# A two-stream decoder kernel: masked keys written from PSUM, context keys projected ahead of the norm, and norms in wide instructions

## What was changed

1. In the causal attention ScalarE writes the four masked key copies of a group straight from PSUM, as in the other attentions; the dense tile, VectorE's masking and their semaphore are gone.
2. In both cross attentions the key and value projections, the keys' bias, split, select and stacking are placed beside the norm ahead of them; the transposes of x and the query projection follow.
3. A layernorm's last step was four instructions (subtract the mean, multiply) on 128 columns after the reciprocal root arrived; now one instruction of 512 columns subtracts the mean before it arrives and one multiplies after it. The unit norm is cut in the same way.
4. The interleaving strings of all engines are new, since steps were added, removed and moved.

```diff
@@ ORDER_OF: all five strings are replaced
...
@@ class Attention
+        self.context = kind.startswith("cross")
+        self.norm = {"cross 0": "norm 1", "cross 1": "norm 4"}.get(name)
@@ place_select
+        if self.context and i % 2 == 0:
+            return at(self.norm, 0.55 + 0.03 * i)
@@ tensor: attention
-                            pe.wait_ge(w.turned_out, turn_no(a.round, "x 1"))
-                        else:
-                            pe.wait_ge(w.turned_out, turn_no(a.round, "x 4"))
                         mm(bank[1][:, 0:a.nk], a.wk, src[:, 0:a.nk], start=True, stop=True).then_inc(w.projected, 1)
-                        yield at(f"{a.name} select")
-                        mm(bank[0], a.wq, w.x_T[:, :], start=True, stop=True).then_inc(w.projected, 1)
+                        if not a.context:
+                            mm(bank[0], a.wq, w.x_T[:, :], start=True, stop=True).then_inc(w.projected, 1)
...
                     for where, what, n in a.start():
+                        if a.context and (what, n) == ("select", 1):
+                            yield from turn_x(w, a.round, between, a.past("stacked") + NG)
+                            yield at(f"{a.name} select", 0.2)
+                            pe.wait_ge(w.turned_out, turn_no(a.round, f"x {between}"))
+                            mm(bank[0], a.wq, w.x_T[:, :], start=True, stop=True).then_inc(w.projected, 1)
@@ scalar: attention, stack_rows
-                        if keys and a.kind == "causal":
-
-                            copy(w.k_dense[0:ST, G, :], w.bank[a.bank_of("select", i)][0:ST, :]).then_inc(w.stacked, 1)
-                            return
...
+                    if a.context:
+                        for G in range(NG):
+                            yield a.place_select(2 * G)
+                            stack_rows(2 * G)
+                        yield at(a.norm, 0.85)
+                        take(w, a.round, w.x_T[:, :], w.bank[0], f"x {between}")
@@ vector: attention, causal
-                        for G in range(NG):
-
-                            yield a.place_select(2 * G)
-                            dve.wait_ge(w.stacked, a.past("stacked") + 2 * G + 1)
-                            for g in range(GH):
-                                last = V.tensor_scalar(w.k_st[0:ST, G, g, 0:a.nk], w.k_dense[0:ST, G, 0:a.nk],
-                                                       colmask[0:ST, g:g + 1], None, ALU.mult)
-                            last.then_inc(w.k_masked, 1)
-                            if G == 1:
-                                states()
+                        yield a.place_select(2)
+                        states()
@@ vector: layernorm
-                def layernorm(w, npow, phase, dst):
+                def layernorm(w, npow, phase, dst, beside=None):
                     statistics(w)
-                    yield from rsqrt(w, npow, phase, w.mv[:, :, 1], LN_EPS)
-                    for i in range(NT):
-                        last = V.tensor_scalar(dst[:, i, 0:D], w.r[:, i, :], w.mv[:, i, 0:1],
-                                               w.rstd[:, (npow[0] - 1) % NORMS, i:i + 1], ALU.subtract, ALU.mult)
-                    return last
+                    wide = lambda a: a.unsqueeze(2).to_broadcast([P, NT, D])
+
+                    def centre():
+                        link(V.tensor_tensor(w.r[:, :, :], w.r[:, :, :], wide(w.mv[:, :, 0]), ALU.subtract))
+                        if beside is not None:
+                            beside()
+
+                    yield from rsqrt(w, npow, phase, w.mv[:, :, 1], LN_EPS, then=centre)
+                    return V.tensor_tensor(dst[:, :, 0:D], w.r[:, :, :], wide(w.rstd[:, (npow[0] - 1) % NORMS, :]), ALU.mult)
@@ vector: new_x
+                        def new_x(phase, next_one=None):
+                            def context():
+                                split(w, next_one, 0)
+                                values(w, next_one)
+
+                            last = yield from layernorm(w, npow, phase, w.x, context if next_one else None)
```

More of the change, by code:

```diff
@@ L312 @@
+        "1113112211311111212132321118181145"
     ),
     "vector": (
[L314 to L317, removed]
@@ L759, in turn, with attention @@
                     last.then_inc(w.turned, 1)
-                def attention(w, a):
+                def attention(w, a, between=None):
                     bank = w.bank
@@ L764, in attention @@
                     if a.expert is None:
-                        yield at(f"{a.name} select")
+                        opening = at(a.norm, 0.05) if a.context else at(f"{a.name} select")
+                        yield opening
                         if a.name == "lin":
@@ L807, in take_bank @@
                                 pe.wait_ge(w.hidden_out, NT * ((TOPK + 1) * b.round + b.expert + 1) + m + 1)
+                            elif held == "select":
+                                pe.wait_ge(w.stacked, b.past("stacked") + b.nth_select(m))
                             else:
@@ L1138, in batch @@
                         yield from attention(w, lin)
-                        yield from turn_x(w, it, 1)
-                        yield from attention(w, cross0)
+                        yield from attention(w, cross0, 1)
                         yield at("unit norm", 0.8)
@@ L1277, in batch @@
                                 last.then_inc(w.linear_done, 1)
-                        yield from turn_x(w, it, 4)
                         if it == 0:
-                            yield at("cross 1 select")
+                            yield at("norm 4", 0.02)
                             pe.wait_ge(built, BUILT["mask biases"])
-                        yield from attention(w, cross1)
+                        yield from attention(w, cross1, 4)
                         yield at("norm 5", 0.75)
@@ L1309, in take, with attention @@
                     copy(dst, bank).then_inc(w.turned_out, 1)
[L1311 to L1322, removed]
+                def attention(w, a, between=None):
                     def stack_rows(i):
                         G, keys = i // 2, i % 2 == 0
-                        act.wait_ge(w.selected, a.past("selected") + i + 1)
-                        if keys and a.kind == "causal":
-                            copy(w.k_dense[0:ST, G, :], w.bank[a.bank_of("select", i)][0:ST, :]).then_inc(w.stacked, 1)
-                            return
+                        act.wait_ge(w.selected, a.past("selected") + a.nth_select(i))
                         if not keys:
@@ L1337, in stack_rows @@
                         last.then_inc(w.stacked, 1)
+                    k_bank, q_bank = (1, 0) if a.expert is None else [a.bank_of("project", i) for i in range(2)]
+                    yield at(a.norm, 0.1) if a.context else at(f"{a.name} select", 0.05 if a.expert else 0)
+                    act.wait_ge(w.projected, a.past("projected") + 1)
+                    actv(w.k_full[:, 0:a.nk], w.bank[k_bank][:, 0:a.nk], ACT.Identity, bias=a.bk,
+                         scale=a.k_scale).then_inc(w.biased, 1)
+                    if a.context:
+                        for G in range(NG):
[3 more added lines that the diff above has]
+                        take(w, a.round, w.x_T[:, :], w.bank[0], f"x {between}")
+                    yield at(f"{a.name} select", 0.15 if a.expert else 0)
+                    act.wait_ge(w.projected, a.past("projected") + (3 if a.context else 2))
+                    if a.expert is not None:
+                        act.wait_ge(w.e_bias, a.nth + 1)
+                    actv(w.q_full, w.bank[q_bank], ACT.Identity, bias=a.bq, scale=a.scale).then_inc(w.biased, 1)
                     def weights(G, tile):
@@ L1360, in attention @@
                     for i in range(2 * NG):
-                        if i not in a.late:
+                        if i not in a.late and not (a.context and i % 2 == 0):
                             yield a.place_select(i)
@@ L1417, in batch @@
                         yield from attention(w, lin)
-                        yield at("norm 1", 0.8)
-                        take(w, it, w.x_T[:, :], w.bank[0], "x 1")
-                        yield from attention(w, cross0)
+                        yield from attention(w, cross0, 1)
                         yield at("unit norm", 0.8)
@@ L1463, in batch @@
                         take(w, it, w.kx_T[:, :], w.bank[2], "kx")
-                        yield at("norm 4", 0.8)
-                        take(w, it, w.x_T[:, :], w.bank[0], "x 4")
-                        yield from attention(w, cross1)
+                        yield from attention(w, cross1, 4)
                         yield at("norm 5", 0.8)
@@ L1491, in link, with split @@
                     dve.wait_ge(dve_step, step[0])
+                def split(w, a, i):
+                    full, hi, lo, n = ((w.k_full, w.k_hi, w.k_lo, a.nk), (w.q_full, w.q_hi, w.q_lo, S))[i]
```

(54 more changed lines are left out.)

112 lines of the change are left out of this document (47 added, 65 removed).

## The computation

```python
# layer 0
x = _layernorm(x + causal_linear_attention(x))       # q, k = relu(.) + 1e-6; out = num / den, cumulative over tokens
x = _layernorm(x + cross_attention(x, ctx_1024))     # keys and values from ctx alone, queries from x
x = x + soft_slot_mlp(rms_norm(x))                   # dispatch and combine weights, gelu MLP on 512 slots
# layer 1
...
x = _layernorm(x + linear_feature_attention(x))
x = _layernorm(x + cross_attention(x, ctx_1024))
x = _layernorm(top-2-of-4 expert encoder layers(x))  # each: softmax self-attention, layernorm, relu MLP, layernorm

def _layernorm(x, axis=-1, eps=1e-05):
    m = jnp.mean(x, axis=axis, keepdims=True)
    v = jnp.var(x, axis=axis, keepdims=True)
    return (x - m) / jnp.sqrt(v + eps)
```

## Where the time went without the edit

| | before |
|---|---|
| profiled execution | 1350.98 us |
| its span | 1349.2 us |
| PE busy | 1196.7 us (89%) |
| DVE (VectorE) busy | 928.2 us (69%) |
| ACT (ScalarE) busy | 718.5 us (53%) |
| POOL (GpSimd) busy | 87.7 us (6%) |
| mean granted TensorE clock | 0.944 of full |
| chain that ended last | PE 61%, DVE 25%, ACT 10%, issue 3% |

### Profiler output for the unedited kernel

The page is one execution under the profiler, slowest core; times in us unless marked ns, Lnnn a source line. Parts: engine busy times, 40 slices in busy tenths (PEclk is TensorE's granted clock), DMA queues, the critical chain, the costliest instruction groups (busy, mean ns, idle before and its releaser), DMA issues.

```text
span 1349.2 us, 20097 instructions
## 1 busy us (share of the span) xinstructions
PE 1196.7 (89%) x7518; PEld 572.9 (42%) x7518; DVE 928.2 (69%) x2481; ACT 718.5 (53%) x1360; POOL 87.7 (6%) x85
## 2 busy tenths in 40 slices
PE   6979898889979999998878889989998899999895
PEld 3743355544432333443355435554543223343333
DVE  7887641557488788787488873455665887787946
ACT  2346334325457787766424544314444577877582
POOL 1010000100000000001111000010000000000002
PEclk9999998879979999999899999998898899999998
DMA  8000000000110000010101000000002000000100
GB/s 214 2 1 1 1 1 0 1 0 1 38 54 0 1 1 1 1 30 30 28 1 29 1 1 1 1 1 0 1 1 66 25 1 1 0 1 0 48 12 16
DMA packets 16088, 20.80 MB, mean 15 GB/s; under 512 B 4153, under 2 KB 11965, under 8 KB 15977
## 3 DMA queue, kind: packets, MB, share of 16 engines
q1 hardware_dynamic: 15993, 19.53, 5.1%
HBM read 18.45 MB, written 1.05 MB: 14 GB/s over the span
## 4 chain that ended last, share of the span: by engine, by line
PE 61%; DVE 25%; ACT 10%; issue 3%; DMA 1%; POOL 0%; SPq 0%; POOLq 0%; DVEq 0%; ACTq 0%
PE psum L888 7%; PE psum L971 7%; DVE neg_max L1567 6%; PE psum L850 5%; ACT k_st L1335 5%; PE psum L948 4%; PE psum L979 2%; PE psum L856 2%; DVE stats L1667 2%; PE psum L758 2%; ACT pt L1352 2%; PE psum L1061 2%; PE psum L1070 2%; PE psum L839 1%; PE psum L1268 1%
## 5 line engine op out<-in xcount | busy, mean ns | idle before, releaser
L1567 DVE TENSOR_REDUCE neg_max<-psum 128x1 f32<-128x512 f32 x512 | 326.8, 683 | 63.7 <-PE psum L850 60.8
L1352 ACT ACTIVATE pt<-psum 128x512 f32<-128x512 f32 x512 | 280.2, 608 | 118.7 <-PE psum L888 116.6
L888 PE MATMUL psum<-q_st,k_st 104*128 104x512 f16 (+1 forms) x640 | 229.9, 389 | 25.6 <-DVE neg_max L1567 11.5
L850 PE MATMUL psum<-k_st,q_st 96*128 96x512 f16 x512 | 188.0, 399 | 20.0 <-ACT k_st L1335 6.1
L1571 DVE TENSOR_REDUCE neg_max<-psum 128x2 f32<-128x320 f32 x256 | 115.9, 484 | 42.8 <-PE psum L859 31.3
L971 PE MATMUL psum<-pt,v 128*32 128x512 f32 x1024 | 139.6, 620 | 0.1
L1335 ACT ACTIVATE k_st<-psum,colmask 96x160 f16<-96x160 f32 (+1 forms) x256 | 116.7, 540 | 35.9 <-PE psum L840 35.2
L888 PEld LDWEIGHTS psum<-q_st,k_st 104*128 104x128 f16 (+1 forms) x640 | 61.8, 98 | 142.7 <-DVE neg_max L1567 53.7
L1345 ACT ACTIVATE pt<-psum 128x512 f32<-128x512 f32 x128 | 75.4, 604 | 86.6 <-PE psum L891 52.8
L699 POOL TENSOR_TENSOR rstd<-var,half 128x4 f32<-128x4 f32 x44 | 45.2, 1027 | 1051.9 <-DVE var L1657 1051.8
L850 PEld LDWEIGHTS psum<-k_st,q_st 96*128 96x128 f16 x512 | 48.8, 99 | 145.0 <-ACT pt L1352 34.5
(11 more groups left out here) (254 smaller groups left out, 1863.0 us busy)
## 6 DMA issues: line engine op xcount, KB each, us to landing
ew<-in_ew SPq DMA_DIRECT2D x8, 578.0 KB, 4.7
er<-in_er SPq DMA_DIRECT2D x8, 384.0 KB, 4.8
ein<-in_ew SPq DMA_DIRECT2D x8, 193.0 KB, 2.4
x_T<-in_x_T SPq DMA_DIRECT2D x4, 256.0 KB, 3.0
x<-in_x SPq DMA_DIRECT2D x4, 256.0 KB, 3.6
out<-x SPq DMA_DIRECT2D x4, 256.0 KB, 2.4
pt<-in_wq_t SPq DMA_DIRECT2D x1, 512.0 KB, 4.4
pt<-in_wk_t SPq DMA_DIRECT2D x1, 512.0 KB, 5.2
```

The costliest lines, as they stand in the source:

```text
L850: mm(out[:, 0:a.nk], w.q_st[0:ST, G, qt * P:(qt + 1) * P], w.k_st[0:ST, G, g, 0:a.nk], start=True, stop=True).then_inc(w.max_scored, 1)
L888: last = mm(out, w.k_st[0:K, G, g, kt * P:(kt + 1) * P], w.q_st[0:K, G, :], start=True, stop=a.kind != "cross_full")
L1352: actv(w.pt[:, u % 2, g, :], bank, ACT.Exp).then_inc(w.weighted, 1)
L1567: V.tensor_reduce(w.neg_max[:, G, qt, g:g + 1], w.bank[a.bank_of("max", n)][:, 0:a.nk], AX.X, ALU.max, negate=True).then_inc(w.reduced, 1)
```

## Expected

TensorE is busy for 89% of the span, so only waiting can shrink, with VectorE setting the pace where causal attentions start. Gains of 9 + 3.5 + 5 = 17.5 us, less 3.5 us, gave 1339 us, range 1319 to 1358 us.

## Timing with the edit

Faster: a run takes 0.56% less time than it did.

The kernel after took 1342.65 us (median of 5 runs, 1342.08 to 1346.64), the kernel before 1351.34 us beside it (5 runs, 1348.55 to 1353.49). The ratio is 0.9944, 95% interval 0.9924 to 0.9964: 0.56% faster, 8.7 us between the medians. The profiled execution took 1346.64 us, its span 1344.8 us, at a mean granted clock of 0.943. It is the slowest of the five, so the traces show 4.4 us of the 8.7 us (spans 1349.2 and 1344.8 us).

What follows compares the result with a forecast made beforehand.

Steps and rivals of the forecast that it cites:

- Masks to ScalarE: Causal attentions: VectorE sets the pace, 18 us of masking leave it, and half is counted as time won, 9 us.
- the strongest way to the other side: Causal key select chain becomes bound by ScalarE, bank held 2.4 instead of 0.58 us: 1364 us; slower by over 0.5%: 0.18.
- Wide norms: 24 norms: 0.45 us less on each, 11 us, of which the other stream hides two thirds: 3 to 4 us won.
- Early context keys: Eight cross attentions: key writes no longer stand between new x and first scores, 0.6 us each, 5 us won.
- 3.5 us off for a new interleaving: Taken off the 17.5 us sum: new interleaving shifts waits elsewhere, and four writes instead of one copy hold a PSUM bank.

## Review

### Why the forecast time was near and its reasons wrong

**The main cause.** The kernel after is 8.7 us faster (ratio 0.9944) because VectorE does the centring of the experts' norms in a step of its own, later than before, in an interleaving that was made with that step. The step is a line of `rsqrt` that the shortened diff does not show:

```diff
                     if then is not None:
-                        link(then())
+                        yield at(phase, 0.4)
+                        then()
```

With the centring put back right behind the variance in all norms but those ahead of the cross attentions, and nothing else changed, the kernel took 1359.92 us, ratio 1.0050 to the kernel before: all of the gain is gone, and more. The lost time lies in the two expert stages, 8.8 and 7.5 us. There VectorE's row maxima (0.68 us each) feed TensorE through three banks. Stats, mean, variance, centring and accumulation in one piece are 3.3 us without a maximum; TensorE's next weight load waited 2.30 us against 0.84 us, its matmuls stood still for 1.39 us, and a microsecond and a half later they ran at half speed (two in 1.06 us instead of 0.60 us). The granted clock fell from 1.00 before the gap to 0.50 of full, the lower of its two levels (1.2 and 2.4 GHz), and was back at 1.00 some 6 us behind the gap. "TensorE: Matmul & The Clock Gate" of the Trainium skill, section "What's actually happening", says that the clock is let through by how busy TensorE has been; the trace agrees in this. Over the two expert stages the same matmuls kept TensorE busy for 7.7 us more, about half of the loss; the other half was waiting.

The step alone is not enough. In the kernel before with its old interleaving it changed nothing (1352.69 beside 1353.72 us), though row maxima then stood between variance and centring at eight norms as in the kernel after, and the stretches without a maximum were as short. In the old code under the new interleaving it took the time from 1388.28 to 1372.14 us. So a shorter piece on VectorE pays only where the strings of the other engines use the room. What in the new strings uses it is not shown, and they were made with the step, so a part of the 14 us can be the price of taking out a step that they count on.

With the centring put back, all that is left of the change makes the kernel 0.5% slower than it was before.

**The prediction named 1339 us, the measured 1342.65 us lies in its range, and the direction is right. Two of its three terms don't hold, and the third is open.**

- *Masks to ScalarE, 9 us won, since VectorE was busy for 27 to 28 of 30 us at the causal attentions.* The reading of the busy time was right and the step from it, that time is won where the masks leave, was wrong. In the trace of the kernel before no wait is put down to them; the wait of 2.43 us at a select that the prediction points at ended with VectorE's product of the states (line 1546, 1.66 us, right behind one group's 1.13 us of masks), which the change keeps. With VectorE's masks put back into the kernel after, nothing changed (1344.48 us, ratio 0.9935 against 0.9944). With the masks alone moved in the kernel before, it was 14 us slower (1367.07 beside 1352.88 us), and nearly all of that lay at the causal attentions of the second round. This is what the prediction had named as the strongest way to the other side, a bank held for 2.4 us instead of 0.58 us: in the trace of that run four masked writes take 2.41 us and TensorE waits 2.21 us behind them. Relief of a busy engine is worth only what waited for that engine.
- *Wide norms, 3 to 4 us won.* The last step went from 1.11 to 0.69 us as forecast. What was left out is that GpSimd's root takes 1.38 instead of 1.02 us where the wide subtraction starts ahead of it, which gives back 0.36 of 0.42 us; in the kernel after this is so in 16 of 28 norms. With the narrow norms put back into the kernel after, it took 1342.22 us, ratio 0.9920 against 0.9944: no gain. The forecast let the other stream hide two thirds of the saving; of the remaining third, and of what the other 12 norms save, the runs show nothing.
- *Early context keys, 5 us won, since their writes no longer stand between new x and the first scores.* This was not measured by itself. The trace shows a cost beside the gain: the copy of new x starts 4.2 us after x is done in the mean of the eight cross attentions, and 1.0 us in the kernel before. ScalarE's stacking of the four key groups takes 4.6 us and in the first of them starts only 0.9 us ahead of x (73.63 and 74.54 us). A kernel in which the copy of x goes ahead of the last key group took only 0.5 us of that wait away and changed nothing (1343.50 us, ratio 0.9945), so the price of the wait stays open, and so does the worth of the term.
- *3.5 us off for a new interleaving that shifts waits elsewhere.* The sign was wrong for the stage that mattered. The full diff has the new step in `rsqrt` and new strings for the whole program, and the prediction priced only the stages that the change's words name. The last expert stage, with the same matmuls before and after, became 8.3 us shorter; up to it, with the stages for which the change was made, the kernel after was 4.4 us behind.

So the near hit is luck: two gains that weren't there, one that nobody measured, and one not looked for.

**What stays open.** The old code under the new interleaving, with the centring later, is at 1.0129, and the kernel after at 0.9944, some 25 us. Old masks and narrow norms, each by itself, change nothing in the kernel after; both together weren't tried. So what is left is the place of the context keys, or the fit of strings that were made for other steps. The traces point at the cross attentions: of 26 us that the second stream is behind, 18.6 us lie from norm 1 to norm 2 and from norm 4 to norm 5. But the two weren't separated, and early keys under the old interleaving weren't tried.

### What to carry to other kernels

In a program whose engines follow a fixed merged order, look at how long each engine is held in one piece and what waits behind the piece, and not at its busy share: in the new order, cutting 3.3 us of norm work where maxima could go in between was worth 14 us, and taking 18 us off the same engine in another stage nothing. The cut by itself is no gain; in the old order the same cut was worth nothing, since a piece and the order around it pay together. When a change brings new steps and a new order, price the stages that it doesn't name, and expect single parts to be worth something else in the old order than in the new (here the masks, 14 us slower in one and no difference in the other). Before two traces are compared stage by stage, count the instructions in each: 190 matmuls had changed sides here. A time that comes out as forecast says nothing of its reasons; take each part out of the new kernel before believing it.

### What the runs showed of the hardware that was not expected

GpSimd's 128x4 root took 1.02 us (median of 44) in the kernel before and with narrow norms, and 1.38 us when VectorE had just started a 128x512 TENSOR_TENSOR with both inputs in SBUF. The timeline of the kernel after shows one: the subtraction starts at 179.25 us and lasts 0.68 us, and the root, started at 179.43 us, lasts 1.38 us. "SBUF — State Buffer" of the Trainium skill, section "SBUF: two separate sides", says that VectorE with two SBUF inputs and a GpSimd instruction that reads SBUF share a pair of ports, which one has to itself for a whole instruction. The measured delay goes that way; it is 0.36 us, less than the 0.50 us for which the two overlap until the subtraction ends.

It comes only in this order. In the kernel after 16 roots took 1.38 or 1.39 us, each with the wide instruction started 0.17 or 0.18 us ahead of it. Where the root had started first, neither was longer: at 71.44 us a root of 1.02 us with the subtraction from 71.88 us on, 0.68 us, and so in seven more. For this order the trace does not bear out that one has to wait for the other's whole instruction.

ScalarE's four masked writes of 96x512 took 2.41 us back to back, 0.60 us each, where the line's mean for one is 0.69 us: one starts before the last has ended. So the busy time of a line divided by its count is the price of one more in a row, and the mean is not.
